# Gate logits carried as extra columns of the value product and the output projection

### Which function is being tuned?

```python
def _layernorm(x):
    return (x - mean(x)) / sqrt(var(x) + 1e-5)
h = gelu((layernorm(x) * ln_gamma + ln_beta).reshape(128, 64, 512) @ W + b)
# attention, 8 heads of 16, sequences of 64
xn = _layernorm(h)
q, k, v = xn @ Wq.T, xn @ Wk.T, xn @ Wv.T
scores = einsum('bld,hd,bsd->bhls', q, mixing, k) + (xn @ Wb.T)[over s]
h = h + (softmax(scores / 4) @ v) @ Wd.T + bd
# routing: each token goes to the best of 6 experts
xg = _layernorm(h)
raw = xg @ w_gating
probs = softmax(raw); idx1 = argmax(probs); gate1 = max(probs)
gate2 = max(probs without idx1)
gate1 = gate1 / (gate1 + gate2 + 1e-9)
xe = layernorm(xg, eps=1e-5) * gamma          # in the expert
h = h + gate1 * (gelu(xe @ w1[idx1]) @ w2[idx1])
```

### What does the change do?

Group u-5's normalization, transposes and gate product are taken out. The gate's weights, with their column mean taken off, are six more columns (E) of the value product's weights, and Wd times these weights six more columns of the output projection. Since a normalization only shifts and scales a row, the raw logits come with the residual sum; a GpSimd product scales the first part back by the standard deviation, and VectorE multiplies by the row's scale before the exponential. The choice of the expert starts in step u-4 (`argmax`, 5 operations), goes on in u-5 (`route`, 11), and the scatter moves from u-7 to u-6. One `bn_stats` takes two tokens, interleaved so that its even and odd halves are the two, and `bn_aggr` goes. The value product takes whole tiles of 128 tokens; one of six key products of VectorE goes to ScalarE; the bias sum on GpSimd moves behind the mask product. The fourth tile of the output projection goes to bank 2, since four times 134 columns do not fit into bank 3. The weights of the new columns are worked out once in stage 1.

```diff
-VB = D // 2 + H
 E = 6
+VX = D + H + E
+DX = D + E
...
-GATE, TOKEN, SCALE, SHIFT = 128, 129, 130, 131
+ROWX = ROWW + E
+GATE, TOKEN, SCALE, SHIFT, REST = 0, 1, 2, 3, 4
...
+        wd = w_att_sb[:, 2 * D:2 * D + DX]
+        wv = w_att_sb[:, 2 * D + DX:2 * D + DX + VX]
+        wd_rows = w_att_sb[:, 2 * D + DX + VX:3 * D + DX + VX]
+        wg = wv[:, D + H:VX]
...
+        def v_to(k, i, q, odd):
+
+            o = vb[odd * 64:odd * 64 + 64, k, 4 * i:4 * i + 4].rearrange("p (t q) h c -> p t q h c", q=2)
+            return o[:, :, q, :, odd * VW:odd * VW + DH]
+
+        def v_from(src, q, odd):
+            return src[q * 64:q * 64 + 64, :, odd * 64:odd * 64 + 64].rearrange("p t (h d) -> p t h d", h=HP)
+
...
-        S1, S2, S3, S4, S5, S6, S7 = 1, 2, 3, 4, 5, 6, 7
+        S1, S2, S3, S4, S5, S6 = 1, 2, 3, 4, 5, 6
...
-                    after(b_xn, g + 1)
-                    o = tok_out[:, bass.ds(g * T, T), :]
-                    nc.gpsimd.tensor_tensor(o, o, bias_f[:, 1:2, :].to_broadcast([P, T, D]), ALU.add).then_inc(b_bd, 1)
-                if runs(S1):
...
-                    nc.gpsimd.tensor_copy(cb3[0:SEQ, :, 0], cbf[:, :, :, :]).then_inc(b_cbs, 1)
+                    nc.gpsimd.tensor_copy(cb3[:, 0], cbf[:, :, 0:H]).then_inc(b_cbs, 1)
...
+                    after(b_small, SMALL2 * (g + 1))
+                    nc.gpsimd.tensor_tensor(tok_out[:, bass.ds(g * T, T), D:DX], cbf[:, :, H:H + E],
+                                            sd2[:, k, :].unsqueeze(2).to_broadcast([P, T, E]), ALU.mult).then_inc(b_g1, 1)
...
+                    after(b_xn, g + 1)
+                    after(b_g1, g + 1)
+                    o = tok_out[:, bass.ds(g * T, T), :]
+                    nc.gpsimd.tensor_tensor(o, o, bdx[:, :, :].to_broadcast([P, T, DX]), ALU.add).then_inc(b_bd, 1)
...
-                def norm_routed(tiles):
-
-                    k5 = (par - S5) % 2
-                    if 0 in tiles:
-                        need(act, c_small, SMALL3 * g5 + 5)
-                        need(act, c_xtr, g5 - 1)
-                    for i in tiles:
-                        ins = nc.scalar.activation(xg[:, k5, i, :], row[:, (par - S5) % 4, i, 0:D], ACT.Identity,
-                                                   bias=co3[:, k5, 2, i:i + 1], scale=co3[:, k5, 0, i:i + 1])
-                    if T - 1 in tiles:
-                        ins.then_inc(c_xg, 1)
+                g1, g3, g5 = u - S1, u - S3, u - S5
...
-                        need(act, c_xtr, g5 + 1)
-                        need(act, c_gate, g5)
-                        nc.scalar.activation(xgt[:, :], bank[3][:, :], ACT.Copy).then_inc(c_xt, 1)
+                        need(act, c_rt, ROUTE * g5 + 1)
+                        nc.scalar.activation(rt[:, 1, :, :], rt[:, 6, :, :], ACT.Exp).then_inc(c_exp, 1)
...
-                        h = 5 + t
-                        ins = nc.scalar.activation(kmix[:, k1, h, :], kt[:, k1, :], ACT.Copy, scale=mix_sb[:, h:h + 1])
+                        for h in ((5, 6), (7,))[t - 1]:
+                            ins = nc.scalar.activation(kmix[:, k1, h, :], kt[:, k1, :], ACT.Copy, scale=mix_sb[:, h:h + 1])
...
+                def values(i):
+
+                    for b in range(2):
+                        c = (2 * i + b) * P
+                        ins = mm(bank[3 - i][:, b * VX:(b + 1) * VX], xnt[:, k1, c:c + P], wv,
+                                 start=True, stop=True, skip_group_check=True)
+                    ins.then_inc(b_v, 1)
...
+                            need(pe, b_kt, g1 + 1)
                         else:
-                            need(pe, c_xt, g5)
+                            need(pe, b_va, NG)
+                            need(pe, c_res, g4)
                         for i in range(T):
-                            ins = mm(bank[3][:, i * D:(i + 1) * D], ctxt[:, i * P:(i + 1) * P], wd, start=True,
-                                     stop=True, skip_group_check=True)
+                            dst = bank[3][:, i * DX:(i + 1) * DX] if i < 3 else bank[2][:, 2 * VX:2 * VX + DX]
+                            ins = mm(dst, ctxt[:, i * P:(i + 1) * P], wd, start=True, stop=True, skip_group_check=True)
                         ins.then_inc(c_wd, 1)
+                    if t == 1 and runs(S1):
+                        need(pe, b_kt, g1 + 1)
+                        values(1)
...
+                        need(pe, c_z, ARGMAX * (g5 + 1))
...
-                    if t == 3 and runs(S5):
-                        need(pe, c_xt, g5 + 1)
-                        c = PV_END
-                        for i in range(T):
-                            ins = mm(bank[1][:, c + i * E:c + (i + 1) * E], xgt[:, i * P:(i + 1) * P], wg_sb,
-                                     start=True, stop=True, skip_group_check=True)
-                        ins.then_inc(c_gate, 1)
...
-                        for i in (1, 0):
-
-                            need(pe, b_kt if i else b_qt, g1 + 1)
-                            if i == 0 and runs(S4):
-                                need(pe, c_res, g4 + 1)
-                            for b in range(T):
-                                c = (i * T + b) * SEQ
-
-                                mm(bank[3 - i][0:64, b * VB:b * VB + VB], xnt[:, k1, c:c + SEQ], wv_even,
-                                   start=True, stop=True, skip_group_check=True)
-                                ins = mm(bank[3 - i][64:128, b * VB:b * VB + D // 2], xnt[:, k1, c:c + SEQ], wv_odd,
-                                         start=True, stop=True, skip_group_check=True)
-                            ins.then_inc(b_v, 1)
-                    if t == 2 and runs(S5):
-                        need(pe, c_xg, g5 + 1)
-                        if runs(S1):
-                            need(pe, b_va, g1 + 1)
-                        elif runs(S4):
+                        need(pe, b_qt, g1 + 1)
+                        if runs(S4):
                             need(pe, c_res, g4 + 1)
-                        else:
-                            need(pe, c_xt, g5)
-                        for i in range(T):
-                            ins = nc.tensor.transpose(bank[3][:, i * P:(i + 1) * P], xg[:, k5, i, :], ident)
...
-                        for q in range(2):
-                            ins = nc.tensor.transpose(bank[2][0:CB, q * P // 2:(q + 1) * P // 2].bitcast(BF16),
-                                                      cb3[:, q].rearrange("p a t h -> p (a t h)"), ident_bf[:, :])
-                        ins.then_inc(b_cbtr, 1)
+                        nc.tensor.transpose(bank[2][0:CB, 0:P // 2].bitcast(BF16), cb3[:, :, :, :].rearrange("p a t h -> p (a t h)"),
+                                            ident_bf[:, :]).then_inc(b_cbtr, 1)
                     if t == 3 and runs(S3):
                         need(pe, b_cn, T * g3 + T)
...
+                for i in range(0, T, 2):
+                    ins = v_.bn_stats(st2[:, k, i:i + 2, :].rearrange("p j c -> p (j c)"),
+                                      pair(tok_out[:, bass.ds(g * T + i, 2), 0:D]))
                 ins.then_inc(b_stats, 1)
...
+                z = row[:, kr, :, ROWW:ROWX]
+                need(dve, c_z, ARGMAX * g + n - 1)
                 if n == 1:
-                    need(dve, c_gate, g + 1)
-                    ins = v_.tensor_reduce(r4[:, 0, :], gate_ps, X, ALU.max)
+                    need(dve, c_res, g + 1)
...
+                    need(dve, c_z, ARGMAX * g + 2)
+                    need(dve, c_small, SMALL3 * g + 4)
+                    ins = v_.tensor_tensor(rt[:, 6], rt[:, 0], bc(co3[:, kr % 2, 0, :]), ALU.mult)
+                if n == 2:
+                    need(dve, c_pre, g + 1)
+                    ins = v_.tensor_tensor(rt[:, 4], pre_ps, base[:, :].unsqueeze(1).to_broadcast([P, T, E]), ALU.add)
+                if n == 3:
+                    ins = v_.tensor_tensor(base[:, :], all_ps, base[:, :], ALU.add)
+                if n == 4:
+                    ins = v_.tensor_tensor(rt[:, 5], rt[:, 4], oh_bf[:, :, :], ALU.mult)
+                if n == 5:
+                    ins = v_.tensor_reduce(pos[:, kr, :], rt[:, 5], X, ALU.max)
                 if n == 6:
...
-                if n == 14:
-                    ins = v_.tensor_copy(pos[:, kr, :], r4[:, 5, :])
...
-                        v_.tensor_tensor(row[:, kr, :, 0:D], bank[3][:, :].rearrange("p (t d) -> p t d", t=T),
-                                         tok_out[:, bass.ds(g4 * T, T), :], ALU.add).then_inc(c_res, 1)
+                        if runs(S1):
+                            need(dve, b_v, 2 * g1 + 1)
+                        v_.tensor_tensor(row[:, kr, 0:3, REST:ROWX], bank[3][:, 0:3 * DX].rearrange("p (t d) -> p t d", t=3),
+                                         tok_out[:, bass.ds(g4 * T, 3), :], ALU.add)
+                        v_.tensor_tensor(row[:, kr, 3:4, REST:ROWX], bank[2][:, 2 * VX:2 * VX + DX].unsqueeze(1),
```

(176 more changed lines are left out.)

156 lines of the change are left out of this document (67 added, 89 removed).

### What does the profiler show before the change?

How to read it: one execution, slowest core, us unless ns; L and a number is a source line. 1 busy time by engine, 2 the same in 40 slices (tenths; PEclk the granted TensorE clock), 3 DMA queues, 4 the chain that set the end, 5 groups by cost and what they waited for, 6 DMA issues and landing times.

```text
span 596.1 us, 17134 instructions
## 1 busy us (share of the span) xinstructions
PE 512.6 (86%) x4769; PEld 401.2 (67%) x4770; DVE 424.6 (71%) x1552; ACT 364.3 (61%) x805; POOL 354.6 (59%) x575
## 2 busy tenths in 40 slices
PE   2899999968999989998988989997409999999992
PEld 1799999824556656555655656565309999999992
DVE  6968889237788999999987998897454555455550
ACT  2799999856767677676765767764204444444440
POOL 6678788533355467677655766676742445445453
PEclk9999999979999999998997989999558999999997
DMA  9466559000000000000000000000121222222220
GB/s 324 135 172 184 169 172 282 4 2 2 2 1 2 3 12 18 11 20 21 20 10 10 18 19 9 20 24 24 37 77 46 66 70 63 68 62 69 64 65 14
DMA packets 30328, 35.65 MB, mean 60 GB/s; under 512 B 5040, under 2 KB 18994, under 8 KB 30274
## 3 DMA queue, kind: packets, MB, share of 16 engines
q1 hardware_dynamic: 25344, 26.21, 15.6%
q0 software_dynamic: 4256, 8.53, 4.2%
q10 hardware_dynamic: 674, 0.27, 0.2%
HBM read 25.66 MB, written 9.66 MB: 59 GB/s over the span
## 4 chain that ended last, share of the span: by engine, by line
PE 58%; POOL 13%; DVE 11%; issue 11%; ACT 3%; DMA 2%; POOLq 1%; SPq 0%; DVEq 0%; ACTq 0%
PE bank L860 11%; PE bank L867 10%; PE bank L715 7%; PE bank L659 5%; POOL rows L371 4%; PE bank L737 3%; PE bank L672 3%; DVE xs L1014 3%; PE bank L775 3%; POOL rs L351 3%; PE bank L788 3%; PE bank L728 2%; PE bank L789 2%; POOL cbm L420 2%; PE bank L718 2%
## 5 line engine op out<-in xcount | busy, mean ns | idle before, releaser
L458 POOL DMA_INDIRECT out<-eo,er x69 | 67.8, 983 | 78.8 <-DVE eo L1159 76.2
L371 POOL DMA_INDIRECT rows<-row,pos x64 | 66.5, 1039 | 25.8 <-issue 15.3
L1152 DVE TENSOR_SCALAR xs<-w_sb,cols 128x512 f32 x69 | 33.6, 488 | 63.2 <-PE bank L860 62.5
L860 PE MATMUL bank<-ext,xs 128*128 128x128 f32 x552 | 75.6, 281 | 0.1
L715 PE MATMUL bank<-xs,qt 128*64 128x512 f32 x256 | 71.7, 639 | 3.0 <-POOL cbm L420 3.0
L867 PE MATMUL bank<-w_sb,xs 128*128 x552 | 73.7, 277 | 0.0
L1028 DVE TENSOR_REDUCE mx<-bank 128x8 f32<-128x512 f32 x64 | 43.6, 682 | 38.8 <-PE bank L718 35.6
L659 PE MATMUL bank<-w_sc,xt 128*128 128x128 f32 x512 | 70.1, 281 | 0.0
L860 PEld LDWEIGHTS bank<-ext,xs 128*128 128x128 f32 x552 | 68.7, 196 | 1.4 <-issue 1.4
L628 ACT ACTIVATE xs<-bank 128x512 f32<-128x512 f32 x69 | 41.2, 597 | 45.3 <-PE bank L860 45.2
L867 PEld LDWEIGHTS bank<-w_sb,xs 128*128 128x128 f32 x552 | 68.0, 194 | 0.1
(11 more groups left out here) (162 smaller groups left out, 1140.2 us busy)
## 6 DMA issues: line engine op xcount, KB each, us to landing
xs<-in_x SPq DMA_DIRECT2D x64, 256.0 KB, 2.8
er<-rows SPq DMA_DIRECT2D x69, 66.0 KB, 1.9
w_sb<-in_w SPq DMA_DIRECT2D x12, 256.0 KB, 4.9
out<-eo,er POOLq DMA_INDIRECT x69, 2.3
rows<-row,pos POOLq DMA_INDIRECT x64, 2.4
rows<-pad SPq DMA_DIRECT2D x12, 66.0 KB, 2.6
cst<-in_cf SPq DMA_DIRECT2D x1, 493.0 KB, 5.2
w_att_sb<-in_w_att SPq DMA_DIRECT2D x1, 260.0 KB, 7.3
```

Source lines behind the costliest of these rows:

```text
L371: nc.gpsimd.indirect_dma_start(out=rows[:, :], out_offset=bass.IndirectOffsetOnAxis(ap=pos[:, k, t:t + 1], axis=0), in_=row[:, k, t, :], i ...
L458: nc.gpsimd.indirect_dma_start(out=out, out_offset=bass.IndirectOffsetOnAxis(ap=token, axis=0), in_=eo[:, on.k(0, 4), :], in_offset=None, ...
L860: ins = mm(bank[2 + on.k(2)][:, c * P:(c + 1) * P], w1c[:, on.k(2), c * P:(c + 1) * P], ext[:, on.k(2), :], start=True, stop=True, skip_gr ...
```

### How long did it take before?

| | before |
|---|---|
| median (three runs) | 598.3 us (595.89 to 598.96) |
| profiled execution, its span | 596.1 us |
| whole span, busy | TensorE 86%, VectorE 71%, ScalarE 61%, GpSimd 59% |
| 150 to 180 us, 30.00 us, busy | TensorE 27.93, VectorE 24.04, ScalarE 21.86, GpSimd 13.37 us |
| 250 to 340 us, 90.00 us, busy | TensorE 80.94, VectorE 78.75, ScalarE 59.73, GpSimd 61.35 us |
| 420 to 450 us, 30.00 us, busy | TensorE 8.45, VectorE 13.14, ScalarE 4.99, GpSimd 16.72 us |

### What happened to the run time?

Run time went up by 2.0%.

The changed kernel takes 609.36 us (median of four runs, 606.96 to 612.75) against 597.19 us before (median of four, one more than stood behind the 598.3 us above; 595.89 to 598.96): a ratio of 1.0205, 95% interval 1.0157 to 1.0253. It is slower by about 2%, with 15,765 instructions in place of 17,134. The profiled execution has a span of 610.4 us against 596.1 us.

A forecast was written before the change was run, and what follows sets the result against it. Stage 2's loop was taken to have no single limit, with TensorE, VectorE and GpSimd's ordered queue coupled. From 598 us, minus 18 for the steps, minus 12 for the stage's end, plus 1 for stage 1, gave 569 us, range 553 to 586.

The forecast's parts named there:

- A step shorter by 1.1 us, 18 us over 16 steps: Stage 2 loop: work taken from TensorE, VectorE and ScalarE shortens the 17.5 us step by 1.1 us, not the full 1.7.
- its sum for VectorE: Stage 2 step: VectorE loses eight aggregations, 1.3 us, and a key product, about 0.5 us; two residual sums cost a little.
- The end of the stage shorter by 12 us: Stage 2's end, last residual sum to last rows landing: 27 us becomes about 15 without the gate's round trip and a step.
- some five scatters: Stage 2's end: scatters left after the last residual sum, with statistics, coefficients and the choice, in about 15 us.
- Stage 1 longer by 1 us for the gate weights: Stage 1: working out the gate weights may cost 1 us.
- The rival, a longer hand-over of the PSUM banks on TensorE, at 606 us: Stage 2: output projection waiting for bank 2 and key copy, plus GpSimd's steps, adds 1.2 us a step; slower: chance 0.08.

### Why was the prediction wrong?

The prediction was 569 us, a kernel faster by 29 us; it became slower by 12 us.

**The main cause: a VectorE operation that is held by GpSimd.** The logits (the router's scores) used to lie in PSUM, the memory into which TensorE writes; with the change they lie in SBUF, the engines' other memory, beside the residual sum. So the subtraction of the row maximum, the second of the small operations that choose the expert, now has two inputs in SBUF, and it was put where GpSimd runs the mask product (1.9 us) and, by the change's own reordering, right after it the bias sum (1.2 us). It took up to 3.71 us instead of 0.18 us; nine of its 16 executions were held, seven until the bias sum's end and two until the mask product's, to within 0.1 us. The 16 take 27.8 us in place of 2.9 us, and four executions of other small operations with two inputs in SBUF were held for 2.63 to 3.74 us. VectorE works in order, so the scores' maximum, the exponentials and TensorE came late by it. That this is the cause, and not something that merely lies beside it, was shown three ways: with that one subtraction moved to another place, the kernel took 591.05 us; with the bias sum moved on GpSimd alone, 591.35 us; and with the subtraction moved and an operation of the same size, whose result nobody reads, put at its old place, 617.7 us. With both moves it took 584.55 us, so that what the two moves free of the stall is worth some 22 us by the ratios and 25 us by the times, about twice the whole loss of 12.

The Trainium skill, "SBUF — State Buffer", section "Who interferes with whom", states the mechanism: a VectorE instruction with two inputs in SBUF contends with a GpSimd instruction that reads SBUF, over a port pair that they share and that only one holds at a time. The trace agrees as far as the wait goes, with 3.71 us against 0.18 us; the ports themselves no run shows. With both moves a reduction of the same 24 elements, with one input in SBUF, took 0.17 us under the mask product, and the operation with two inputs behind it 1.15 us. But two inputs are not the only case: the kernel before had a warning of the same look in its conversion of four numbers to integers, which has one input. It took 0.99 us in the median, and in ten of sixteen executions it ended with GpSimd's mask product.

Point by point:

- *A step shorter by 1.1 us, 18 us over 16 steps.* This is the step of the prediction that failed: its sum for VectorE held only savings, and the choice's own operations, moved to another place and another memory, were put at no change without a reason. The savings were real: the transposes, the gate product, the aggregations and the normalizations are gone, and TensorE's wait for GpSimd's corrections fell from 11.6 to 3.6 us. But the one subtraction cost 24.9 us more over its 16 executions, and from the first to the last query product 275.3 us passed in place of 262.9, 12.4 us more. With both moves it was 250.9 us, 12.0 us less, which is two thirds of the forecast term. Not all of it need be the forecast savings: the change also took out the conversion to integers, 13.8 us on VectorE in the kernel before and mostly waiting for GpSimd, which the prediction did not count; how the 12.0 us are shared between the two is not shown. Putting two scatters behind the mask product, on top of both moves, did not shorten the kernel (584.89 us): TensorE's waits for GpSimd moved from the mask product to the corrections of the value product. What holds the rest of the forecast is not settled.
- *The end of the stage shorter by 12 us.* The prediction counted from the last residual sum to the landing of the last rows, 27 us before, and forecast 15. It was 456.4 - 435.7 = 20.7 us, 6.2 us shorter. The mechanism, one round trip through the other engines and one step less, was right, and the term was mis-sized: the prediction left "some five scatters" behind that sum, and there are twelve, as there had been before (it had counted eight), with a set of coefficients between them, one behind the other on GpSimd. Of the 6.2 us, 3.4 were lost again ahead of that sum, so that from the last query product to the landing 2.8 us were gained.
- *Stage 1 longer by 1 us for the gate weights.* It was 4.2 us in the profile after, and 2.4 to 3.9 us in those of the five other runs, which all keep this part. VectorE, which works in order, waits 5.12 us at this place for TensorE's column sums, and the statistics of the next group come late by it. From 30 to 40 us TensorE was busy for 7.86 of 10 us in place of 9.85, at a mean granted clock of 0.83 in place of 1.00. That this hole makes up the whole difference is not shown. The timeline of the changed kernel:

```profile
31.53 0.17 DVE L904 SCALAR_TENSOR_TENSOR w_att_sb<-bank,w_att_sb 128x6 f32<-128x6 f32 x1 [5.12 <-PE bank L688]
```

- *The rival, a longer hand-over of the PSUM banks on TensorE, at 606 us.* Its time came near by chance, and its reason does not hold: with the hand-over left as it is, both moves gave 584.55 us.

### What carries over to other kernels?

When an operand moves from PSUM to SBUF, an instruction of the same size can change its cost twelvefold (182 to 2180 ns in the mean here): count how many of a VectorE instruction's inputs lie in SBUF, do not take one input as safe (the conversion was held with one), and look at what GpSimd runs at that place of the step. A short instruction with a long maximum in the profile (four numbers in a microsecond) that ends together with an instruction of GpSimd points to such a hold, and what follows on VectorE pays for it. Put such small instructions where GpSimd has short work, and do not put two long GpSimd instructions behind each other there; and when round trips are taken out of an end phase, count what is left in the longest single queue.

### What did the runs show of the hardware that was not expected?

- The stall can last through more than one GpSimd instruction: in seven of its nine held executions the subtraction waited through the mask product and the bias sum behind it, 3.71 us at the longest, even where its recorded start lay 0.6 us before that of the mask product. In the other two (1.09 and 1.33 us) it ended with the mask product, though the bias sum followed without a gap; what decides between the two is not settled.
- It does not come with every GpSimd instruction. In nine steps of the changed kernel the product of the choice with the exponentials, with two inputs in SBUF, took 0.17 us while GpSimd's power (128x8, 1.67 us, which also reads SBUF) was under way, as at 354.60 in the timeline shown. The Trainium skill, "SBUF — State Buffer", section "Who interferes with whom", makes no exception among GpSimd instructions that read SBUF; the stalls of the changed kernel ended with the mask product (96x1024) or the bias sum (128x536), and why the power did not cause one is not settled.
- The granted clock was lower where the stall was. Over 250 to 380 us its mean was 0.92 in the changed kernel, with TensorE busy for 106.50 of 130 us, so that it ran for a part of the time at the lower of its two levels, 1.2 GHz; with both moves it was 1.00, 2.4 GHz throughout, with TensorE busy for 114.95 us. The kernel before stood at 0.95 with 117.94 us, so the stall of the subtraction is not all that moves the clock. Behind the 3.71 us stall TensorE, which had been busy for 3.67 of 6 us, had a mean of 0.66 over the next 5 us, and the query product's two matmuls took 2.07 us in place of 1.1 us.
